# A recommendation tower with new programs for its engines: projections side by side, a last unit of 6 samples, and a pause behind every second gather

### Which function is being tuned?

```python
e = stack([tbl_f[ids[:, f]] for f in range(26)], axis=1)      # [2048, 26, 64]
x = layer_norm(dense_t @ Wd.T, gd, bd)                        # 256 -> 128
y = layer_norm(einsum('bnd,ed->bne', e, Ws), gs, bs)          # 64 -> 128
y = einsum('bne,pn->bep', y, Wsi)                             # 26 -> 32 features
y = swapaxes(layer_norm(y, gsi, bsi), 1, 2)
T = concatenate([x[:, None, :], y], axis=1)                   # [b, 33, 128]
Z = einsum('bnd,bmd->bnm', T, T)[:, TRIL_I, TRIL_J]           # 528 pairs
z = (layer_norm(Z @ Wl.T, gl, bl) * mask)                     # 512, 384 in use
h = concatenate([z, dense_t], axis=1)
h = maximum(h @ W_top1 + b_top1, 0)
h = maximum(h @ W_top2 + b_top2, 0)
return h @ W_top3                                             # [2048, 1]
```

### What does the change do?

The programs of all engines are written anew. Units are 16 samples per stream seven times, then 10, then 6 (the same ten chunks of row tiles). One copy moves both streams' sums to one tile of 128 rows; each stream's projection contracts 64 rows of it, on top of biases that ScalarE has copied into the bank. Square root and reciprocal become one ScalarE function. Blocks 0 to 2 have 64 samples, and their layers run inside the loop; the last 64 samples are two blocks of 32 with a path of their own, in which layer 1 acts before the scale of the layer norm. Their slots are placed by matmuls with slices of the identity. GpSimd clears the spacer behind every second gather. `gl` and `bl` are folded into W1 and its bias. `tx` is one tile for all samples.

```diff
-US = 16
-UNITS = SS // US
+NS = (16, 16, 16, 16, 16, 16, 16, 10, 6)
+UNITS = len(NS)
...
-BLOCK_UNITS = [(0, 2), (2, 4), (4, 6), (6, 8)]
-SETS = [(0, 1), (2,), (3,)]
-GROUPS = [(0,), (1, 2)]
+BLOCKS = [(0, 64), (64, 64), (128, 64), (192, 32), (224, 32)]
+MERGES = [(0, 16), (16, 32), (32, 48), (48, 56), (56, 61), (61, 64)]
+MERGE_UNIT = (1, 3, 5, 6, 7, 8)
+LAYERS = [(0, 1), (2,)]
...
-                        if n % 3 == 2:
+                        if n % 2 == 1:
                             pool.memset(spacer[:], 0.0).then_inc(s_pace, 1)
-                            pool.wait_ge(s_pace, n // 3 + 1)
+                            pool.wait_ge(s_pace, n // 2 + 1)
...
-                pe.matmul(p_c[h][:], wcg[:], usb[h][:], start=True, stop=True).then_inc(s_c_in, 1)
+                pe.wait_ge(s_u, k + 1)
+                w = NS[k] * PROJ
+                for h in range(STREAMS):
+                    half = slice(D * h, D * h + D)
+                    pe.wait_ge(s_seed, 2 * k + h + 1)
+                    pe.matmul(p_c[h][:, 0:w], wcg[half, :], usb[half, 0:w], start=False, stop=True,
+                              skip_group_check=True).then_inc(s_c_in, 1)
...
+            def place_unit(i):
...
+                for b in range(GS):
+                    at = PROJ * (b % 2) + SLOTS
+                    one = ident[:, PROJ * b:PROJ * (b + 1)]
+                    for j in range(4):
+                        w = min(PLACE, SLOTS - PLACE * j)
+                        pe.matmul(to[PROJ * j:PROJ * (j + 1), 0:w, :, b], one, src[:, at + PLACE * j:at + PLACE * j + w, :],
+                                  start=True, stop=True, skip_group_check=True)
...
+            products(8, 0)
+            products(8, 1)
+            layer3(1)
+            place_unit(4)
+            place_unit(5)
+            tail_out(0)
+            tail_out(1)
+            tail_transpose(0)
+            tail_seed2(1)
+            tail_transpose(1)
+            tail_join(0)
+            tail_join(1)
+            tail_layer1(0)
+            tail_layer1(1)
+            tail_seed1(0)
+            tail_h1(0)
+            tail_h1(1)
+            tail_seed2(0)
+            tail_layer2(0)
+            tail_layer2(1)
+            tail_y(0)
+            tail_y(1)
...
-            def copy_u(k, h):
-                if h == 0:
-                    act.wait_ge(s_u_in, k + 1)
-                need(act, s_c_in, 2 * k - 1 + h)
-                act.activation(usb[h][0:D], p_u[D * h:D * h + D, :], ACT.Copy).then_inc(s_u, 1)
+            def copy_u(k):
+                act.wait_ge(s_u_in, k + 1)
+                need(act, s_c_in, 2 * k)
+                w = NS[k] * PROJ
+                act.activation(usb[:, 0:w], p_u[:, 0:w], ACT.Copy).then_inc(s_u, 1)
+
+            def seed(k, h):
...
+                need(act, s_t, 2 * k - 1 + h)
+                w = NS[k] * PROJ
+                act.activation(p_c[h][:, 0:w], biases[:].rearrange("p s c -> p (s c)")[:, 0:w], ACT.Copy).then_inc(s_seed, 1)
...
-                act.activation(csd[h][:], cvar[h][:], ACT.Sqrt, bias=epscol[:]).then_inc(s_csd, 1)
+                act.activation(crstd[h][:, 0:w], cvar[h][:, 0:w], ACT.Abs_reciprocal_sqrt, bias=epscol[:]).then_inc(s_crstd, 1)
...
-                dve.reciprocal(crstd[h][:], csd[h][:]).then_inc(s_crstd, 1)
```

More of the change, by code:

```diff
@@ L27 @@
 LIVE = 384
+ZL = LIVE // P
 H1, H2 = 512, 256
@@ L36 @@
 PERIOD = 13
-PERIOD_S = PERIOD * P // NF
-US = 16
-UNITS = SS // US
+NS = (16, 16, 16, 16, 16, 16, 16, 10, 6)
+UNITS = len(NS)
+FROM = [sum(NS[:k]) for k in range(UNITS + 1)]
+FIRST = [STREAMS * f for f in FROM]
+WHOLE = 7
+ENDS = [-(-f * NF // P) for f in FROM]
+CHUNKS, UNIT_CHUNKS = [], []
+for k in range(UNITS):
+    cuts = (ENDS[k], ENDS[k] + 2, ENDS[k + 1]) if k == 0 else (ENDS[k], ENDS[k + 1])
+    CHUNKS += list(zip(cuts[:-1], cuts[1:]))
+    UNIT_CHUNKS.append(len(CHUNKS))
+CHUNK_TILES = max(hi - lo for lo, hi in CHUNKS)
+SPAN = 6
 GS = 4
-UG = STREAMS * US // GS
-SPAN = 6
 SLOTS = PROJ // 2
@@ L180, in build @@
-        tx = [sb(f"tx{i}", [P, STREAMS * US // 2, TW]) for i in range(2)]
+        usb = sb("usb", [P, max(NS) * PROJ])
+        biases = sb("biases", [P, max(NS), PROJ])
+        csq = [sb(f"csq{h}", [P, max(NS), PROJ]) for h in range(2)]
+        cvar = [sb(f"cvar{h}", [P, max(NS)]) for h in range(2)]
+        crstd = [sb(f"crstd{h}", [P, max(NS)]) for h in range(2)]
+        tx = sb("tx", [P, B // 2, TW])
         zst = sb("zst", [P, B // GS, TW])
         zs = sb("zs", [P, PLACE, B])
-        raw = [sb(f"raw{n}", [P, CW]) for n in SETS[0]]
@@ L193, in build @@
[L193 to L195 removed]
+        raw = [sb(f"raw{n}", [P, CW]) for n in range(BIG)]
+        junk = [sb(f"junk{n}", [P, CW]) for n in range(len(BLOCKS))]
+        junk3 = [sb(f"junk3_{i}", [P, D]) for i in range(2)]
+        lss = sb("lss", [P, len(BLOCKS)])
@@ new lines, in build @@
+        lrs = sb("lrs", [P, len(BLOCKS)])
+        z = [sb(f"z{n}", [P, CW]) for n in range(BIG)]
+        hpart = sb("hpart", [P, H1 // P, B])
+        zT = [sb(f"zT{g}", [P, ZL, layer_samples(g)[1]]) for g in range(len(LAYERS))]
+        h1in = [sb(f"h1in{g}", [P, H1 // P, layer_samples(g)[1]]) for g in range(len(LAYERS))]
+        h1 = [sb(f"h1_{g}", [P, H1 // P, layer_samples(g)[1]]) for g in range(len(LAYERS))]
+        h2 = [sb(f"h2_{g}", [P, H2 // P, layer_samples(g)[1]]) for g in range(len(LAYERS))]
@@ L196, in build @@
+        traw = [sb(f"traw{i}", [P, TCW]) for i in range(2)]
+        trT = [sb(f"trT{i}", [P, ZL * TS]) for i in range(2)]
+        ths = [sb(f"ths{i}", [P, P]) for i in range(2)]
+        th1 = [sb(f"th1{i}", [P, P]) for i in range(2)]
+        typ = [sb(f"typ{i}", [P, 1]) for i in range(2)]
         y = sb("y", [1, B])
-        carrier = sb("carrier", [1, 2 * BLOCKS])
-        spacer = sb("spacer", [P, 2 * PAUSE])
+        carrier = sb("carrier", [1, len(MERGES)])
         def bank(name, n=1):
@@ L288, in build @@
         s_zT = sem("zT_ready")
[L289 to L294, removed]
-        s_y = sem("y_ready")
+        s_h1_in = sem("h1_in_psum")
+        s_h1add = sem("h1_sum_ready")
+        s_h1 = sem("h1_ready")
+        s_h2_in = sem("h2_in_psum")
+        s_h2 = sem("h2_ready")
+        s_y_in = sem("y_in_psum")
+        s_y = sem("y_ready")
+        s_tT_in = sem("tail_outT_in_psum")
+        s_tT = sem("tail_outT_ready")
+        s_tl_in = sem("tail_layer1_in_psum")
+        s_ths = sem("tail_layer1_scaled")
+        s_th_in = sem("tail_h1_in_psum")
+        s_th1 = sem("tail_h1_ready")
+        s_tm_in = sem("tail_layer2_in_psum")
+        s_typ = sem("tail_y_parts_ready")
+        s_ty_in = sem("tail_y_in_psum")
         s_out = sem("out_written")
@@ L406, in products @@
                 pe.wait_ge(s_t, n + 1)
[L407 to L415, removed]
+                if n == 0:
+                    pe.wait_ge(s_xT, 2)
+                    pe.wait_ge(s_xs, 1)
@@ new lines, in products @@
+                pairs = NS[k] // 2
+                if k < WHOLE:
+                    target, start = p_z[h], 0
+                    need(pe, s_zst, staged(k - 1, h))
+                else:
+                    target, start = p_z[k - WHOLE], h * pairs
+                    pe.wait_ge(s_zst, staged(WHOLE - 1, k - WHOLE))
+                    if k == WHOLE:
+                        pe.wait_ge(s_zsp, 1)
+                        pe.wait_ge(s_zspv, 1)
+                for i in range(pairs):
+                    g, q = (start + i) // 2, (start + i) % 2
+                    pair = tx[:, FIRST[k] // 2 + h * pairs + i, :]
+                    last = pe.matmul(target[2 * PROJ * q:2 * PROJ * q + 2 * PROJ, g * TW:(g + 1) * TW],
@@ L427, in interaction_out @@
                     if n == 1:
-                        pe.wait_ge(s_raw, 1)
+                        pe.wait_ge(s_zT, 1)
                     if n == 2:
-                        pe.wait_ge(s_rt, len(CHUNKS))
-                    if n == 3:
-                        pe.wait_ge(s_u, 2 * UNITS)
+                        pe.wait_ge(s_y, 1)
+                first, size = BLOCKS[n]
                 for m in parts:
-                    for j in range(COLT):
-                        last = pe.matmul(out_bank[n][BS * j:BS * j + BS, 0:CW], zs[:, m, n * BS:(n + 1) * BS],
+                    for j in range(2):
+                        last = pe.matmul(p_m[BS * j:BS * j + BS, 0:CW], zs[:, m, first:first + size],
                                          wl[:, m, j * CW:(j + 1) * CW], start=(m == 0), stop=(m == PLACE - 1),
@@ new lines, in tail_out @@
+            def tail_out(i):
+                n = BIG + i
+                first, size = BLOCKS[n]
+                pe.wait_ge(s_zsp, (1, 3)[i])
+                pe.wait_ge(s_zspv, (1, 3)[i])
+                if i == 0:
+                    pe.wait_ge(s_y, 2)
+                else:
+                    pe.wait_ge(s_rt, len(CHUNKS))
+                for m in range(PLACE):
+                    for j in range(4):
```

(272 more changed lines are left out.)

941 lines of the change are left out of this document (441 added, 500 removed).

### What did one profiled run look like?

One profiled execution on the slowest core, in us unless ns is written; L12 is line 12 of the kernel. 1 busy time (PEld: TensorE's weight loads), 2 busy tenths in 40 slices (PEclk: granted clock), 3 DMA queues, 4 the chain that ended last, 5 costly groups with the idle time before them and its releaser, 6 DMA issues.

```text
span 137.1 us, 2011 instructions; the slowest of 8 cores (126.2 to 137.1 us)
## 1 busy us (share of the span) xinstructions
PE 96.8 (71%) x667; PEld 61.6 (45%) x667; DVE 74.7 (54%) x218; ACT 64.5 (47%) x177; POOL 67.8 (49%) x76
## 2 busy tenths in 40 slices
PE   0056947979999655814679167669899598298893
PEld 0034815723237441613246154255656255257891
DVE  0589453812956924346925440797999697613000
ACT  3000003570605365329294324569768964963233
POOL 3388888888878888888888788000000000000000
PEclk9999997799999997797777997799999999999999
DMA  3861751154061110011111011000000000000000
GB/s 107 194 213 19 216 210 29 19 118 150 19 173 23 31 22 19 19 29 24 19 19 28 20 19 19 10 5 0 0 5 5 0 0 0 0 5 0 0 0 0
DMA packets 3116, 6.13 MB, mean 45 GB/s; under 512 B 1249, under 2 KB 1506, under 8 KB 2978
## 3 DMA queue, kind: packets, MB, share of 16 engines
q1 hardware_dynamic: 1010, 3.60, 9.0%
q0 software_dynamic: 1664, 1.71, 6.6%
q10 hardware_dynamic: 432, 0.69, 1.9%
HBM read 6.00 MB, written 0.00 MB: 44 GB/s over the span
## 4 chain that ended last, share of the span: by engine, by line
PE 33%; ACT 19%; another core or an unknown queue 12%; issue 12%; DVE 10%; POOL 6%; DMA 6%; ACTq 0%; DVEq 0%; POOLq 0%
PE p_m L532 6%; PE p_c L401 6%; ACT zs L726 5%; POOL rows L342 5%; DMA rows<-table_in,idx 3%; PE p_q L370 3%; PE p_z L415 3%; DMA ids_sb<-ids_in 3%; PE p_z L516 2%; PE p_u L386 2%; PE p_m L465 2%; PE p_c L465 2%; ACT usb L686 2%; DVE tx L1013 2%
## 5 line engine op out<-in xcount | busy, mean ns | idle before, releaser
L342 POOL DMA_INDIRECT rows<-table_in,idx x52 | 50.1, 963 | 17.4 <-issue 10.3
L401 PE MATMUL p_c<-usb,wcg 128*128 128x512 f32 x32 | 20.3, 751 | 2.9 <-issue 1.5
L415 PEld LDWEIGHTS p_z<-tx 128*64 128x64 f32 x256 | 10.4, 152 | 13.8 <-issue 6.8
L415 PE MATMUL p_z<-tx 128*64 128x68 f32 x256 | 12.6, 246 | 5.5 <-DVE tx L1013 5.2
L347 POOL MEMSET spacer<- 128x1024 f32 x17 | 16.4, 966 | 0.1
L370 PE MATMUL p_q<-gram,rowsT 128*128 128x128 f32 x52 | 8.9, 305 | 8.0 <-issue 4.4
L983 DVE TENSOR_TENSOR prod<-p_q,rows 128x384 f32<-128x384 f32 (+3 forms) x10 | 5.0, 502 | 16.3 <-remote 8.5
L386 PE MATMUL p_u<-mix,rows_n 128*128 128x192 f32 (+4 forms) x64 | 10.4, 306 | 4.1 <-issue 3.0
L700 ACT ACTIVATE csq<-p_c 128x512 f32<-128x512 f32 x16 | 9.5, 595 | 7.6 <-PE p_c L401 7.4
L1004 DVE TENSOR_REDUCE cvar<-csq 128x16 f32<-128x512 f32 x16 | 10.8, 680 | 3.3 <-ACT csq L700 3.3
L370 PEld LDWEIGHTS p_q<-gram,rowsT 128*128 128x128 f32 x52 | 7.0, 201 | 12.1 <-issue 7.5
(11 more groups left out here) (142 smaller groups left out, 148.8 us busy)
## 6 DMA issues: line engine op xcount, KB each, us to landing
wl<-wl_in SPq DMA_DIRECT2D x1, 1280.0 KB
w<-w_in SPq DMA_DIRECT2D x2, 512.0 KB
rows<-table_in,idx POOLq DMA_INDIRECT x52
w<-w_in SPq DMA_DIRECT2D x1, 768.0 KB
dense_pack<-dense_pack_in SPq DMA_DIRECT2D x1, 384.0 KB
rows_pack<-rows_pack_in ACTq DMA_DIRECT2D x1, 256.0 KB, 3.4
mix_pack<-mix_pack_in ACTq DMA_DIRECT2D x1, 247.0 KB, 6.8
small_pack<-small_pack_in ACTq DMA_DIRECT2D x1, 174.5 KB
```

The costliest lines, as they stand in the source:

```text
L342: pool.indirect_dma_start(rows[:, t, h, :], None, A["table"], bass.IndirectOffsetOnAxis(ap=idx[:, n:n + 1], axis=0),).then_inc(s_landed[c] ...
L401: pe.matmul(p_c[h][:], wcg[:], usb[h][:], start=True, stop=True).then_inc(s_c_in, 1)
L415: last = pe.matmul(p_z[h][2 * PROJ * q:2 * PROJ * q + 2 * PROJ, g * TW:(g + 1) * TW], pair[:, 0:2 * PROJ], pair, start=True, stop=True)
```

### What were the times without the change?

| quantity | value |
|---|---|
| time, median of 3 runs | 139.27 us (138.61 to 139.8) |
| the profiled execution: its time, its span | 138.85 us, 137.1 us |
| spans of cores 0 to 7 | 130.9, 137.1, 131.8, 128.3, 128.5, 126.2, 128.5, 127.5 us |
| PE (matmul) busy | 96.8 us, 71% of the span |
| VectorE (DVE) busy | 74.7 us, 54% |
| ScalarE (ACT) busy | 64.5 us, 47% |
| GpSimd (POOL) busy | 67.8 us, 49%, all of it before 86 us |
| mean granted TensorE clock of core 1 | 0.938 |

### Did it help?

Run time went down by 5.2%.

The new kernel takes 132.07 us (132.02 to 132.5, 3 runs) against 139.27 us: a ratio of 0.948, with a 95% interval of 0.938 to 0.958. The profiled execution took 132.5 us with a span of 130.6 us. All eight spans now lie together: 129.1, 129.0, 129.1, 130.6, 129.4, 126.9, 126.1 and 129.3 us. Before, seven cores needed 126.2 to 131.8 us and core 1 alone 137.1. The median of the eight spans was 128.5 us and is 129.1 us. So the typical core has gained nothing; the slowest has.

A forecast was written before the change was run, and what follows sets the result against it. The gather feed was taken as first limit, with a backlog behind it: last gather's end near 93.5 us plus a 34 us tail gives 127.5, plus 2 of stalls 129.5, plus 1.75 above span 131.3 us; range 125 to 138.

The forecast's parts named there:

- the 2 us of stalls: Added to the span of 127.5 us for stalls of the kind the chain of the kernel before shows.
- The feed: GpSimd's 52 gathers as first limit: pausing after every second puts the last start near 92.5 us, 7.6 us later.
- From the last gather to the last features: First part of the new tail, from the last gather to its features: 6 us.
- From there to the last merge: Second part of the new tail, from the last features to the last merge: 10 us, with 12 samples instead of 32.
- From the merge to y: Third part of the tail: 16 us, slots placed by matmuls, rows not normalised before layer 1, more small dependent steps.
- Projections: TensorE's 20.3 us to about 10, streams side by side; ScalarE regains 4.5 us on u, but 18 seeds cost about 10.
- The pause: GpSimd's 966 ns pause, moved from every third to every second gather: two gathers and a pause take 3.43 us.
- core 1's tail of 51.2 us: Old backlog after the last gather: 13 us to last transposes, 17 to last merge, 19 to y, then output.
- The other side: Seeds behind normalise on ScalarE and roughly 60 small tail matmuls keep the tail at 46 us: 142 us; slower 0.12.

The follow-up runs named there:

- a variant of the new kernel: New kernel with the projections of before (two copies of u, no copied biases, one full-height matmul per stream): 135.58 us on one chip, 135.00 on another.

### Why was the prediction right, and where its account was wrong?

**The main cause.** Two things of the change belong together. The new programs can bear a last gather 7 us later: on an undisturbed core they wait for rows 1.9 us in place of 12.3, and from the last row transposes to the end they take 30.7 us in place of 39.4, in part because layers 1 to 3 of the first two blocks now stand ahead of those transposes. Such a core ends at 126.9 us, where it ended at 126.2; the old programs with the longer pause end there at 134.2 (another chip). The longer pause uses that: it removes waits for TensorE's signals, 23.6 us in all and some 16 in the chain that ended last, from the one core that set the time (137.1 us beside a median of 128.5). With the pause of the kernel before, the new programs took 144.7 us; with the new pause, the old programs took 139.8; both together take 132.1 to 132.2 on two chips. Without any pause the new programs take 184.2 us. The first two of these times come from a chip on which the unchanged new kernel did not run, so the distances between them and 132 us hold as far as chips compare: a variant of the new kernel that ran on two of them differed by 0.6 us.

**The time, 131.3 us against 132.07.** The total was right within 0.8 us, and the direction too. That the total came so close was luck: the stretch from the last gather to the last features came out 8 us longer than forecast and the one up to the last merge 1 us longer, but the one from there to y was 5.4 us shorter, and the 2 us of stalls did not come.

**The feed.** A pause behind every second gather was to put the last gather at 92.5 us: it started at 92.1. That the feed is the first limit holds for the old programs alone: there the chain lay on GpSimd to 52% on an undisturbed core, and to 53% on the slowest once the pause was lengthened. The chain of the new kernel has no GpSimd in it. On cores 4 to 7 the new programs took 124.5 to 125.3 us with no pause, 124.8 to 127.4 with one behind every third gather, and 126.1 to 129.4 with one behind every second, the last on another chip. TensorE holds 60% of the chain on the slowest core, at a mean granted clock of 0.76 between 40 and 80 us (slices from half to full clock). That TensorE's order sets the loop fits these numbers; no run changed that order alone.

**From the last gather to the last features: 6 us were forecast, 14 were measured** (from 93.1 us, the last gather's end, to 107.15). This is the step that failed. TensorE's fixed order puts layers 1 to 3 of the first two blocks ahead of the last transposes, which so start as late as 99.8 us on the slowest core (95.7 to 98.6 on the others), and the third block's product with `wl` (2.5 us) between them and the last features.

**From there to the last merge (the copy that joins the last unit's pair products) 10 us, measured 11** (118.28). Right within 1 us; it took 17 before, with 32 samples in the last unit in place of 12.

**From the merge to y 16 us, measured 10.6** (128.83). Mis-sized the other way; it was 19.3 us before. From the start of the last merge until the last slot is in place it takes 1.3 us (118.28 to 119.55), with slots placed by matmuls, and took 3.6 us (115.90 to 119.53), with slots copied by ScalarE and VectorE. What the other parts gave (blocks of 32 samples, layer 1 ahead of the scale of the layer norm) was not measured apart.

**Projections.** The forecast was about 10 us less of TensorE, 4.5 us less and 10 us more of ScalarE. All three came: 20.3 to 10.4 us, 9.4 to 4.9 us for the copies of u, and 9.9 us for the copied biases. But the 20.3 us were those of the disturbed core, and an undisturbed one needed 17.3. With the old form put back into the new kernel, TensorE's projections rose by 5.5 us only (10.4 to 15.9), and the time by 2.8 us. The Trainium skill ("TensorEngine Tiling (Array Packing)", section "Theoretical Speedup") promises up to twofold for a small dimension of 64 or less, here the contraction. The trace agrees: at full granted clock the four 64-row pieces of a pair took 1.13 us together and the four 128-row pieces 1.98, 1.75 times as long.

**The pause.** The forecast counted it only as a delay of 7.6 us, and the core's long waits as 2 us of stalls that stay. In truth it was what let the slowest core keep up, worth 12.5 us to these programs (144.7 against 132.2, on two chips). Nor were the spans of the eight cores weighed: the typical core stood at 128.5 us before and stands at 129.1 after, so the stages read off core 1's tail of 51.2 us mixed the disturbance with the work.

**The other side**, said to be a tail of 46 us and a time of 142, was that ScalarE's copied biases and the many small matmuls of the last blocks hold the end up. The tail from the last gather's end is 37.5 us (130.6 - 93.1). Ahead of all projections TensorE stood idle for 1.3 us, 1.1 of them for ScalarE's copy of u, so the biases did not hold it up. The small matmuls do make up most of the chain behind the last merge, and there are some 220 of them where 60 were forecast, but the whole stretch lasted 10.6 us.

**What stays open.** Why a stream of gathers delays TensorE's news to the other engines, and why on cores 0 to 3 of one chip, or above all on core 5 of another, was not tried; nor whether it is GpSimd's issuing of the gathers or their traffic that does it. Nor is it known whether the pause must be a write by GpSimd or only a gap. Of what the new programs give, only the projections' 2.8 us were measured apart; the smaller last unit, the layers inside the loop and the slots placed by matmuls were not.

### What carries over to other kernels?

When the metric is the slowest core, compare its chain with that of a typical core before anything is summed: here 8.6 us (137.1 against a median of 128.5) lay mostly in a disturbance and not in the work. A pause between indirect gathers is then a tuning value with two sides, a later feed and a freer core, and the right one changes when the programs behind it change; tune the two together. A wait that nothing on the core's own engines ends, on instructions that all wait for the same engine, is worth following up: here such waits grew from 23.6 us on one core (with the old programs) to some 80 to 120 us on each of four (with the new ones and no pause), summed over their engines.

### What did the hardware show that was not expected?

- With 52 gathers of 128 rows at about one each 1.22 us and no pause, cores 0 to 3 of the chip lost some 50 us (spans 177.4 to 182.0 us; TensorE of core 3 stood idle from 21.2 to 53.2 us), and cores 4 to 7 ran undisturbed (124.5 to 125.3 us).
- On core 3 a matmul's result was taken up 18 to 36 us behind its reported end in three places, while TensorE itself followed VectorE and ScalarE within 0.1 us.
- With a pause behind every third gather one core of a chip ends last by far: core 1 in all 5 runs of the new programs on one chip (141.3 to 143.8 us beside 124 to 134), core 5 in all 7 of the old on another (134.5 to 141.0 us). In the traces its neighbours have a little of it too: cores 0 and 3 had 2.5 and 4.0 us of such waits when core 1 had 13.4.
